# One-hot matrices kept in DRAM between the layers of a graph network, and attention's query product in bf16 parts

## The diff under test

The window shrinks from 48 to 42 nodes. GCN keeps what it makes: each group's fp32 one-hots are stored to DRAM, and TensorE also transposes them; ScalarE copies the transposes out in fp32 and in bf16 and stores both. GATv2 and attention no longer make one-hots, transposes or wide copies: SyncE loads the one-hots and their transposes, GATv2 in fp32, attention in bf16 and three times, one under the other. Attention's query rows are split into three bf16 parts between GATv2 and attention (ScalarE rounds, GpSimd subtracts), stored, and loaded as windows of 3 x 42 rows, so that one bf16 product of 126 rows stands in place of the fp32 product of 48. Stores of the window tables get a semaphore of their own, on which the gathers no longer wait.

The core of the diff (`kept` is true in GATv2 and attention on the narrow path):

```diff
-STORES = {GAT1: PARTS[GAT1] + 2, GAT2: PARTS[GAT2] + 2, GCN: NB, GATV2: 2 * NB, ATTN: 2 * NB}
+STORES = {GAT1: PARTS[GAT1], GAT2: PARTS[GAT2], GCN: NB, GATV2: NB, ATTN: NB}
+WIN_STORES = {GAT1: 2, GAT2: 2, GATV2: NB, ATTN: NB}
+NARROW_NODES = 42
...
+        kept_oh = dram("one_hots_kept", (GROUPS * P, GT * NARROW_NODES))
+        kept_t = dram("one_hots_t_kept", (GROUPS * 4 * NARROW_NODES, 4 * P))
+        kept_tb = nc.dram_tensor("one_hots_t_kept_bf16", (GROUPS * 4 * NARROW_NODES, 4 * P), BF16, kind="Internal").ap()
+        qtab = nc.dram_tensor("query_parts_table", (TROWS, 3 * D), BF16, kind="Internal").ap()
...
+        oh_sums = oh_mem[:, 2 * QT * P:2 * QT * P + 2 * GT * NARROW_NODES].rearrange("p (k n) -> p k n", n=NARROW_NODES)
...
+        turned_q = ohT[:, :, :].rearrange("p a b -> p (a b)").bitcast(BF16).rearrange("p (t e) -> p t e", t=4)
+        win_q = win[:, :, :].rearrange("p a b -> p (a b)").bitcast(BF16)[:, 0:8 * D].rearrange("p (s f) -> p s f", f=D)
+        bare_tb = msg[:, :, :, :].rearrange("p a b c -> p (a b c)").bitcast(BF16)[:, 0:8 * P].rearrange(
+            "p (s e) -> p s e", s=2)
+        q_parts = [ering[:, n, 0:6 * D].bitcast(BF16).rearrange("p (i s f) -> p i s f", i=TB, s=3) for n in range(2)]
+        q_rest = [by_row(tq_sb[:, n, :]) for n in range(2)]
...
+        def kept(path, q):
+
+            return path is NARROW and q in (GATV2, ATTN)
+
+        def loads_of(path, q):
+
+            return 48 if kept(path, q) and q == ATTN else 16
...
+        NARROW = Path(QT, NARROW_NODES, signal("accumulated_narrow", {**per_group(10), GCN: 8 * GROUPS}), 10, 8)
...
+                    if kept(path, q):
+                        sp.wait_ge(hn_turned.sem, hn_turned.at(q, NB))
+                        for a in range(2):
+                            sp.wait_ge(turned_out[a].sem, turned_out[a].at(GCN + 1, 0))
...
+                            rows = bass.ds(gr.g * (4 * W) + t * W, W)
+                            if kept(path, q) and q == GATV2:
+                                sp.dma_start(turned(path, q, t)[:W, :], kept_t[rows, :]).then_inc(turned_in[t].sem, 16)
...
+                            elif kept(path, q):
+                                for m in range(3):
+                                    sp.dma_start(turned_q[W * m:W * (m + 1), t, :], kept_tb[rows, :]).then_inc(
+                                        turned_in[t].sem, 16)
...
+                                if kept(path, q) and q == ATTN:
+                                    for m in range(3):
+                                        sp.dma_start(win_q[W * m:W * (m + 1), gr.par * 4 + n, :],
+                                                     qtab[bass.ds(starts[n], W), m * D:(m + 1) * D]).then_inc(win_in[n].sem, 16)
+                                else:
+                                    sp.dma_start(slot, wtab[q][bass.ds(starts[n], K), :]).then_inc(win_in[n].sem, 16)
+                        if kept(path, q):
+                            if some(gr.g * 4 - 4):
+                                sp.wait_ge(agg_mm.sem, agg_mm.at(q, gr.g * 4 - 4))
+                            sp.dma_start(oh_sums[:, gr.par * GT:(gr.par + 1) * GT, :],
+                                         kept_oh[bass.ds(gr.g * P, P), :].rearrange("p (k n) -> p k n", n=W)).then_inc(
+                                bare_in[gr.par].sem, 16)
...
+            def less_first(b):
+
+                pool.wait_ge(q_first.sem, q_first.at(ATTN, b + 1))
+                n = len(batch(b))
+                g.tensor_tensor(q_rest[b % 2][:, 0:n, :], q_rows[:, rows_of(b), :], q_parts[b % 2][:, 0:n, 0, :],
+                                ALU.subtract).then_inc(q_less_first.sem, 1)
+
+            def third_part(b):
+
+                pool.wait_ge(q_second.sem, q_second.at(ATTN, b + 1))
+                n = len(batch(b))
+                g.tensor_tensor(q_parts[b % 2][:, 0:n, 2, :], q_rest[b % 2][:, 0:n, :], q_parts[b % 2][:, 0:n, 1, :],
+                                ALU.subtract).then_inc(q_split.sem, 1)
+
+            for b in range(NB + 1):
+                if b < NB:
+                    pool.wait_ge(hn_made.sem, hn_made.at(ATTN, b + 1))
+                    add_bias(ATTN, b, R_O)
+                    less_first(b)
+                if b >= 1:
+                    third_part(b - 1)
...
-                        pe.wait_ge(oh_copied.sem, oh_copied.at(q, gr.g * 4 + t + 1))
...
+                        if kept(path, q):
+                            pe.wait_ge(turned_in[t].sem, turned_in[t].at(q, (gr.g + 1) * loads_of(path, q)))
+                        else:
+                            pe.wait_ge(oh_copied.sem, oh_copied.at(q, gr.g * 4 + t + 1))
...
+                            elif path is NARROW:
+                                last = mm(f, turned_q[0:3 * W, t, e], win_q[0:3 * W, slot, :], start=True, stop=True)
...
+                        if kept(path, q):
+                            pe.wait_ge(bare_in[gr.par].sem, bare_in[gr.par].at(q, gr.half * 16 + 16))
+                        else:
+                            pe.wait_ge(oh_widened.sem, oh_widened.at(q, gr.g * 4 + u + 1))
+                        ones = [oh_sums[:, gr.par * GT + QT * u + j, :] if kept(path, q) else
+                                oh_wide[:, u % 2, j * P:j * P + W] for j in range(QT)]
...
-                        turn_one_hot(gr, 0)
+                        if not kept(path, q):
+                            turn_one_hot(gr, 0)
                         for t in range(4):
-                            if t < 3:
+                            if t < 3 and not kept(path, q):
                                 turn_one_hot(gr, t + 1)
...
+                    def turn_bare(gr, u):
+
+                        pe.wait_ge(oh_made.sem, oh_made.at(q, gr.g * 8 + 2 * u + 1))
+                        if some(gr.g * 4 + u - 1):
+                            pe.wait_ge(bare_copied.sem, bare_copied.at(q, gr.g * 8 + 2 * u - 2))
+                        pe.sem_inc(waited, 1)
+                        for j in range(QT):
+                            last = tr((b_oht, b_feat)[u % 2][0:W, j * P:(j + 1) * P],
+                                      oh_sums[:, gr.par * GT + QT * u + j, :], ident)
+                        last.then_inc(bare_turned.sem, 1)
+
                     def body(gr, before):
                         pe.wait_ge(ea_in[gr.par].sem, ea_in[gr.par].at(q, gr.half * 16 + 16))
                         for u in range(4):
+                            if path is NARROW:
+                                turn_bare(gr, u)
...
+                                bare = oh_sums[:, gr.par * GT + k, :] if path is NARROW else ohT[:, u % 2, j * P:j * P + W]
+                                last = mm(sums_of(path, u, j, ED)[1], ering[:, gr.par, ED * k:ED * (k + 1)], bare,
...
+                pe.wait_ge(loop_feats.sem, loop_feats.at(GATV2, NB))
...
+                    def body(gr, before):
+                        if not kept(path, q):
+                            one_hots_out(gr, before)
...
+                def keep_one_hots(q):
+
+                    def body(gr, before):
+                        for u in range(4):
+                            act.wait_ge(bare_turned.sem, bare_turned.at(q, gr.g * 4 + u + 1))
+                            if some(gr.g * 64 + u // 2 * 32):
+                                act.wait_ge(turned_out[u % 2].sem, turned_out[u % 2].at(q, gr.g * 64 + u // 2 * 32))
+                            func(tq_sb[:W, u % 2, :], (b_oht, b_feat)[u % 2][:W, :], ACT.Copy).then_inc(bare_copied.sem, 1)
+                            func(bare_tb[:W, u % 2, :], (b_oht, b_feat)[u % 2][:W, :], ACT.Copy).then_inc(bare_copied.sem, 1)
+                            act.wait_ge(bare_copied.sem, bare_copied.at(q, gr.g * 8 + 2 * u + 2))
+                            rows = bass.ds(gr.g * (4 * W) + u * W, W)
+                            act.dma_start(kept_t[rows, :], tq_sb[:W, u % 2, :]).then_inc(turned_out[u % 2].sem, 16)
+                            act.dma_start(kept_tb[rows, :], bare_tb[:W, u % 2, :]).then_inc(turned_out[u % 2].sem, 16)
+                        act.wait_ge(oh_made.sem, oh_made.at(q, gr.g * 8 + 7))
+                        act.dma_start(kept_oh[bass.ds(gr.g * P, P), :].rearrange("p (k n) -> p k n", n=W),
+                                      oh_sums[:, gr.par * GT:(gr.par + 1) * GT, :]).then_inc(bare_out[gr.par].sem, 16)
+
+                    each_group(act, body)
+                    for a in range(2):
+                        act.wait_ge(turned_out[a].sem, turned_out[a].at(q + 1, 0))
+                        act.wait_ge(bare_out[a].sem, bare_out[a].at(q + 1, 0))
...
+                def first_part(b):
+
+                    act.wait_ge(tab_made.sem, tab_made.at(ATTN, parts_of(ATTN, b)[-1] + 1))
+                    if some(b - 1):
+                        if path is NARROW:
+                            act.wait_ge(win_stored.sem, win_stored.at(ATTN, 16 * (b - 1)))
+                        else:
```

(99 more changed lines are left out.)

8 lines of the change are left out of this document (2 added, 6 removed).

## The program it belongs to

```python
h = relu(layernorm(x)); x = x + GAT2(relu(GAT1(h)))          # two GATConv layers, 4 heads
h = relu(layernorm(x)); x = x + GCN(h, edge_weight)          # relu(segment_sum(n[src]*hW[src]*w, dst)*n + b)
h = relu(layernorm(x)); x = x + GATv2(h, edge_attr)          # score = att . leaky(xl[src] + xr[dst] + We edge_attr)
h = relu(layernorm(x)); x = x + Attention(h)                 # score = q[dst] . k[src], 8 heads
# in the four softmax passes: m = segment_max(score, dst); e = exp(score - m[dst]);
#   out = segment_sum(e * v[src], dst) / segment_sum(e, dst)
```

## The kernel as it stood

| | before |
|---|---|
| median of 3 runs (lowest, highest) | 3265.81 us (3264.41, 3266.4) |
| the profiled execution: own time, span | 3264.89 us, 3263.1 us |
| TensorE busy (products) | 2345.1 us, 72% |
| GpSimd busy | 2078.6 us, 64% |
| VectorE busy | 1669.9 us, 51% |
| ScalarE busy | 553.4 us, 17% |
| chain that ended last | GpSimd 33%, TensorE 27%, issue 20%, VectorE 13% |
| HBM | 204.86 MB read, 15.10 MB written |

### Its profile

The page is one execution under the profiler, slowest core; times in us unless marked ns, Lnnn a source line. Parts: engine busy times, 40 slices in busy tenths (PEclk is TensorE's granted clock), DMA queues, the critical chain, the costliest instruction groups (busy, mean ns, idle before and its releaser), DMA issues.

```text
span 3263.1 us, 56588 instructions
## 1 busy us (share of the span) xinstructions
PE 2345.1 (72%) x16095; PEld 2017.2 (62%) x16095; DVE 1669.9 (51%) x5229; ACT 553.4 (17%) x1463; POOL 2078.6 (64%) x2136
## 2 busy tenths in 40 slices
PE   2788888568888855555556576776766688888888
PEld 2666666556666644555555465665654577777777
DVE  5444444334444451222223778777785466656554
ACT  2222222112222220000001121111213111111111
POOL 3777777477777747777773666666652655555551
PEclk7555555555555555555555667677775555555555
DMA  3222222122222212222221222222220332222231
GB/s 113 55 54 54 55 54 54 33 54 54 54 54 54 54 36 84 78 78 78 78 78 45 86 71 75 68 76 68 71 58 30 121 87 81 82 86 85 85 86 41
DMA packets 134119, 220.97 MB, mean 68 GB/s; under 512 B 54254, under 2 KB 80301, under 8 KB 133788
## 3 DMA queue, kind: packets, MB, share of 16 engines
q0 software_dynamic: 73216, 165.41, 19.9%
q1 hardware_dynamic: 60828, 54.72, 5.6%
HBM read 204.86 MB, written 15.10 MB: 67 GB/s over the span
## 4 chain that ended last, share of the span: by engine, by line
POOL 33%; PE 27%; issue 20%; DVE 13%; DMA 2%; ACT 2%; DVEq 2%; SPq 0%; ACTq 0%; POOLq 0%
POOL gathered_rows L589 33%; PE bank L768 7%; PE bank L755 5%; DVE scores L1440 4%; PE bank L718 3%; PE bank L772 3%; PE bank L750 3%; PE bank L857 2%; DVE edge_features L1428 2%; DMA gathered_rows<-gather_table,src_index 2%; PE bank L701 1%; PE bank L862 1%; ACT one_hot_t L1062 1%; DVE running_max L1467 1%; DVE acc L1403 1%
## 5 line engine op out<-in xcount | busy, mean ns | idle before, releaser
L589 POOL DMA_INDIRECT gathered_rows<-gather_table,src_index x2080 | 2002.7, 963 | 930.4 <-issue 612.8
L768 PE MATMUL bank<-one_hot,messages 128*128 128x48 f32 x3328 | 759.5, 399 | 22.3 <-DVE acc L1403 14.0
L768 PEld LDWEIGHTS bank<-one_hot,messages 128*128 128x128 f32 x3328 | 700.4, 311 | 73.2 <-DVE acc L1403 50.8
L857 PE MATMUL bank<-one_hot,gathered_rows 128*128 128x48 f32 x832 | 201.4, 417 | 240.2 <-DMA gathered_rows<-gather_table,src_index 160.8
L718 PE MATMUL bank<-identity,one_hot 128*48 128x128 bf16 x1664 | 237.8, 302 | 148.6 <-DVE one_hot L1354 85.4
L857 PEld LDWEIGHTS bank<-one_hot,gathered_rows 128*128 128x128 f32 x832 | 185.3, 328 | 256.6 <-issue 211.7
L772 PE MATMUL bank<-one_hot,weights_and_max 128*9 128x48 f32 x3328 | 322.0, 268 | 0.0
L1062 ACT ACTIVATE one_hot_t<-bank 48x512 bf16<-48x512 bf16 (+1 forms) x364 | 214.0, 588 | 387.0 <-PE bank L718 385.7
L1383 DVE TENSOR_TENSOR messages<-gathered_rows,bank 128x512 f32<-128x512 f32 x416 | 270.4, 670 | 2.8 <-ACT weights_and_max L1076 2.8
L718 PEld LDWEIGHTS bank<-identity,one_hot 128*48 128x48 bf16 x1664 | 152.0, 141 | 188.1 <-issue 183.3
L772 PEld LDWEIGHTS bank<-one_hot,weights_and_max 128*9 128x9 f32 x3328 | 232.4, 120 | 36.1
(11 more groups left out here) (199 smaller groups left out, 2885.4 us busy)
## 6 DMA issues: line engine op xcount, KB each, us to landing
gathered_rows<-gather_table,src_index POOLq DMA_INDIRECT x2080
edge_attr_ring<-in_edge_attr_dram SPq DMA_DIRECT2D x26, 512.0 KB
one_hot_t<-in_edge_attr_t_dram SPq DMA_DIRECT2D x52, 128.0 KB
edge_attr_ring<-in_edge_attr_t_dram SPq DMA_DIRECT2D x52, 128.0 KB, 2.7
window_rows<-window_table SPq DMA_DIRECT2D x208, 1.1 KB, 1.7
window_rows<-window_table SPq DMA_DIRECT2D x104, 32.0 KB, 2.4
gather_table<-node_rows SPq DMA_DIRECT2D x16, 198.0 KB, 3.0
gather_table<-node_rows SPq DMA_DIRECT2D x12, 256.0 KB, 2.3
```

What stands on the lines that cost most here:

```text
L589: g.indirect_dma_start(vring[:, par * GT + k, 0:ROWF[q]], None, gtab[q][:, :], bass.IndirectOffsetOnAxis(ap=idx_all[:, gr * GT + k:gr * GT ...
L768: mm(sums_of(path, u, j, ZR)[0], msg[:, u % 2, j, :], oh_wide[:, u % 2, j * P:j * P + W], start=j == 0 or path is WIDE, stop=j == QT - 1 o ...
L857: mm(sums_of(path, u, j, ED)[0], vring[:, gr.par * GT + QT * u + j, 0:D], oh_gcn[:, u % 2, j * P:j * P + W], start=j == 0 or path is WIDE, ...
```

## Forecast, written ahead of the run

Attention was expected to become bound by its gathers, and GCN to stay so. From 3266 us, less 143 (attention) and 57 (GATv2), plus 25 of costs, gives 3091, told as 3095; range 3045 to 3170, 8 times in 10.

## On the chip

The edit saved 6.6% of the run time.

The changed kernel took 3051.4 us (median of 4 runs, 3047.65 to 3052.59) against 3265.11 us (4 runs of the kernel before): a ratio of 0.9344, 95% interval 0.9328 to 0.936, so 6.6% faster, 214 us. The profiled execution after took 3051.41 us with a span of 3049.5 us.

What follows compares the result with a forecast made beforehand.

Steps and rivals of the forecast that it cites:

- Attention, 143 us forecast: Attention's pass: with less TensorE work it runs at the gathers' pace, about 20.4 us a group, 143 us less.
- GATv2, 57 us forecast: GATv2's pass: without transposes, one-hot making and most of VectorE's wait, 23.7 us a group becomes 21.5, 57 us less.
- a fall towards 0.50: GATv2: TensorE's clock of 0.72 may fall towards GCN's 0.50 as TensorE does less, eating most of the 57 us.
- Costs, 25 us forecast: GCN and seams: 10 us for stores among the gathers, 15 us for splitting queries and first loads.
- The way to slower: GCN's full-price transposes add 150 us; loads slow gathers, attention gains only 90, GATv2 nothing: 3341 us; slower, chance 0.04.

## Review

### Why the prediction was right, and which term was off

The kernel went from 3265.11 to 3051.4 us; 3095 us was forecast, with 3045 to 3170 as the range. The main cause is attention's pass, which had been bound by a loop of TensorE and VectorE and now runs at the pace of its gathers: from its first gather to its last it fell from 656.9 to 519.8 us, at 20.0 us for a group of 16 gathers, with GpSimd waiting 4.0 us in 400 for anything but its own issue. It took both halves of the change to get there. With attention put back as it was the kernel took 3188.1 us, with the loaded one-hots alone 3086.4, with the bf16 query product alone 3090.66; and with both halves but half of attention's gathers left out, the pass fell further, to 465.8 us, and the kernel to 3002.09. The measured time lies only 6 us above the lower end of the range, because the terms erred the same way: each gain was put too small and the costs too high.

- **Attention, 143 us forecast: right in mechanism and size, though not in its parts.** The prediction said that the TensorE time saved on the query product and the transposes, together 7.8 us a group, is more than VectorE's wait, so that the pass falls to the gathers' pace, 20.4 us a group. It fell to 20.0, and 137 us came from the pass and 10 from its tail, 147 in all. By the prediction's TensorE times the product was to save 5.4 us a group and the transposes 2.4 (150.6 less 46.1 us, and 46.1 us, in the 19.3 groups of 500 us); alone, the bf16 product saved 3.8 and the loaded one-hots 3.7 (99.6 and 96.1 us in 26 groups). The sum left out that VectorE no longer makes one-hots and that TensorE no longer waits for them and their copies (27.7 us in 500 before), so that its total of 7.8 comes so near to the 7.5 measured is in part luck. The product went from 0.495 to 0.129 us a tile, nearly to a quarter. The Trainium skill, FP8 and Floating Point Precision, section TensorE Precision Notes, says that true fp32 takes four passes through the array; the ratio here, 3.8, agrees.
- **GATv2, 57 us forecast: right direction, 12 us too small.** The pass fell from 621.2 to 552.1 us, 69.1 less. In 17 groups VectorE's wait for the product fell from 40.6 to 9.8 us, and 19.8 us of making one-hots left VectorE; against this stands a new wait of 7.6 us for the weights. That is 43.0 us in 17 groups, 66 in 26. The prediction took 23.7 us a group before and 21.5 after; over the whole pass it was 23.9 (621.2/26) and 21.2 (552.1/26). This reading is of the two traces; no run took GATv2's parts asunder, and what the narrower window gives there is not shown. The granted clock fell from 0.72 to 0.66, where the prediction had feared a fall towards 0.50 that would eat most of the gain: the 272 products of 17 groups kept TensorE busy for 107.6 us where they had taken 96.6. The gain stands after that loss.
- **Costs, 25 us forecast: this is the term that failed most.** Ten were for GCN, where the stores were expected to get in the gathers' way. They did not: GCN took 520.3 us from its first gather to its last where it had taken 521.8, and all up to GATv2's first gather took 3.6 us less, though DMA traffic in GCN rose from 79 to 122 GB/s and TensorE took on 54 us in 300. The transposes cost 62.2/240 = 0.26 us each, as estimated, and fell into time in which TensorE had waited, for gathers above all (that wait fell from 77.8 to 35.0 us in 300). Fifteen were for the seams, the stretches between the passes; the one between GATv2 and attention cost 6.2.
- **The way to slower**, 3341 us, needed GCN's transposes at 0.447 us and gathers slowed by the loads. The transposes were 0.26 us, and a gather's median stayed at 944 ns in GATv2 and 946 ns in attention, before and after.

The sum by measured terms: -147 for attention with its tail, -69 for GATv2, -4 up to GATv2, +6 for the seam, is -214. Of the 44 us by which the forecast was too high, about 22 are costs that did not come (25 forecast, 6.2 less 3.6 found), 12 are GATv2, 4 are attention, 4 are rounding (3091 was told as 3095) and 1 is the time before (3266 against 3265.11).

What stays open is what sets GATv2's 21.2 us a group in the end. Its chain of waits holds products, sums and scores in turn and no gather; at 1.25 us a gather, the pace in attention, the gathers would allow 20.0.

### What to carry to other kernels

Two savings in the same loop add up only until the next engine's pace is met: read that pace first (here 16 gathers at 0.949 us and 0.285 us of issue) and count the gain as the distance to it, not as the sum of what is taken away. Work that is the same in several passes can be done in the pass where its engines wait for something else, and stored; here 54 us of TensorE in 300 and some 22 MB of stores (the sizes of the three arrays kept) cost GCN nothing that can be seen. A product in fp32 of few rows can be worth splitting into bf16 parts stacked along the rows, when loads can place the copies.

### What the runs showed of the hardware that was not expected

GpSimd's time for a gather did not rise with the other DMA traffic. In attention all DMA traffic rose from 85 to 154 GB/s and the mean of a gather was 949 ns before and 948 after; their issue was 0.285 us each before (88.4/309) and 0.292 after (93.5/320). The length of the gathered rows did not matter to the median either: 944 ns in GATv2 with 512 bytes, 946 in attention with 1,024. The Trainium skill, Perfetto Trace Analysis, section DMA Instruction — SWDGE (GPSIMD), says that the profiled interval of such a DMA ends when its descriptors are made, not when the data has moved. The equal times agree with that; they do not show how long the data took to land.

TensorE's clock did not follow its busy time from pass to pass. In GCN TensorE went from 59% to 77% busy, in attention from 88% to 70%, and the granted clock was 0.50, the lower level of 1.2 GHz, in all four stretches. In GATv2, 72% busy before and 73% after, it was a mixture of the two levels, 1.2 and 2.4 GHz: 0.72, then 0.66. What made the difference between the passes is not shown.

The split of the queries makes a small chain of its own at the seam. The chain of waits after, 2432 to 2480 us (start, length, what), turns once in 5.4 us for each batch of rows:

```profile
2452.07 0.64 ACT edge_attr_ring L1282
2452.78 1.16 POOL edge_features L733
2453.94 1.12 POOL edge_attr_ring L740
2455.08 2.33 DMA query_parts_table<-edge_attr_ring
2457.49 0.64 ACT edge_attr_ring L1282
```

ScalarE rounds, GpSimd subtracts twice (for this batch and for the one before), the parts are stored, and only then does ScalarE start the next batch. With attention put back, without the split, the seam took 107.9 us instead of 117.2, so the split costs 9 us, more than the 6.2 by which the seam grew.
